# The last pass of a two-convolution block: the norm's scale applied by TensorE through a diagonal matrix

### What is the reference?

```python
def block(v, w1, b1, g1, be1, w2, b2, g2, be2):
    out = conv3x3(v, quantize_weight(w1, 8), b1)
    out = relu(batchnorm(out, g1, be1))
    out = conv3x3(out, quantize_weight(w2, 8), b2)
    out = batchnorm(out, g2, be2)           # statistics over all 32 images
    return relu(out + v)

gn = group_norm(x, groups=32)               # per image: a scale s and a bias b per channel
result = x + block(gn, ...)
```

### What does the change do?

ScalarE now writes skip_s*x + skip_b of a quarter of a pair into two banks of PSUM. TensorE adds A2*y to it, as an fp32 matmul of the sums with a 128x128 matrix that has A2 on its diagonal (GpSimd builds it from `bn_avg`, in the space of the first convolution's weights). VectorE makes one pass, max(PSUM, 0) + x, into the slot. For the pair whose sums lie in PSUM it is the other way round: ScalarE scales the sums in place, and TensorE adds skip_s*x through a second diagonal. The first pair is still done as before. The pair in PSUM moves from fourth to second place, the scratch banks of PSUM become a fourth pair of banks of `conv_ps`, 40 small matmuls run just behind the second batch norm's sums, pairs are worked in quarters and the first and last ones stored in smaller pieces, and the buffers are reloaded in an order that fits this.

```diff
--- before.py
+++ after.py
@@ -49,16 +49,18 @@
     SLOT2 = [t + SPILL if t < RES - SPILL else t - (RES - SPILL) for t in range(NP)]
 
 
-    PAIR3 = [*PAIR2[SPILL:2 * SPILL], PAIR2[NP - 1], *PAIR2[2 * SPILL:NP - 1], *PAIR2[:SPILL]]
-    SLOT3 = [*SLOT2[SPILL:2 * SPILL], None, *SLOT2[2 * SPILL:NP - 1], *SLOT2[SPILL:2 * SPILL]]
+    IN_PSUM = 1
+    RELOAD_INTO = (0, 2, 3)
+    PAIR3 = [PAIR2[SPILL], PAIR2[NP - 1], *PAIR2[SPILL + 1:NP - 1], *PAIR2[:SPILL]]
+    SLOT3 = [SLOT2[SPILL], None, *SLOT2[SPILL + 1:NP - 1], *SLOT2[SPILL:2 * SPILL]]
     FREE = SLOT2[NP - 1]
 
 
-    IN_PSUM = SPILL
-    CUTS = [[0, CH, 2 * CH, 4 * CH, 6 * CH, PIX], [0, 4 * CH, PIX]] + [[0, PIX]] * (NP - 2)
-    PARTS = [NQ + 1 if u == IN_PSUM else len(CUTS[u]) - 1 for u in range(NP)]
+    CUTS0 = [0, CH, 2 * CH, 4 * CH, 6 * CH, PIX]
+    PARTS = [len(CUTS0) - 1] + [NQ] * (NP - 1)
     FIRST = [sum(PARTS[:u]) for u in range(NP + 1)]
-    XPARTS = [PARTS[u - 4] if 4 <= u < 6 else 1 for u in range(NP)]
+    STORE_OF = [1, 1, 2, 2] + [NQ] * (NP - 6) + [2, 1]
+    XPARTS = [PARTS[0] if u == 4 else 1 for u in range(NP)]
     XCOUNT = [16 * sum(XPARTS[u % 4:u + 1:4]) for u in range(NP)]
 
     ACT_MADE = [*((t, j) for t in range(3) for j in range(1, 4)), (4, None)]
...
@@ -256,25 +263,30 @@
         def bank_of(ph, t, q, a):
 
             if (ph, t, q) == (1, NP - 1, NQ - 1):
-                return (stat_ps[:, :], wt_ps[:, :].bitcast(F32))[a]
+                return conv_ps[:, NQ - 1, a]
             return conv_ps[:, BUF[q], a]
 
-        def part_of(ap, u, k):
-
-            if u != IN_PSUM:
-                return ap[:, CUTS[u][k]:CUTS[u][k + 1]]
-            halves = ap.rearrange("p (s m) -> p s m", s=2)
-            if k < NQ - 1:
-                return halves[:, :, k * CH:(k + 1) * CH]
-            return halves[:, k - (NQ - 1), (NQ - 1) * CH:NQ * CH]
-
-        def sums_of(u, k):
-
-            if u != IN_PSUM:
-                return part_of(slots[:, SLOT3[u], 0:PIX], u, k)
-            if k < NQ - 1:
-                return conv_ps[:, BUF[k], :, 0:CH]
-            return bank_of(1, NP - 1, NQ - 1, k - (NQ - 1))[:, 0:CH]
+        def part_of(ap, u, first, stop):
+
+            if u == 0:
+                return ap[:, CUTS0[first]:CUTS0[stop]]
+            if u == IN_PSUM:
+                return ap.rearrange("p (s m) -> p s m", s=2)[:, :, first * CH:stop * CH]
+            return ap[:, 2 * first * CH:2 * stop * CH]
+
+        def banked(ap, u, k):
+
+            if u == IN_PSUM:
+                return part_of(ap, u, k, k + 1)
+            return part_of(ap, u, k, k + 1).rearrange("p (s m) -> p s m", s=2)
+
+        def sums_in(k):
+            return conv_ps[:, k, :, 0:CH]
+
+        def out_of(u):
+            return x3_buffers[u % 4] if u == IN_PSUM else slots[:, SLOT3[u], 0:PIX]
+
+        skip_diag, scale_diag = [wmat[0][:, :, :].rearrange("p t o -> p (t o)").bitcast(F32)[:, P * n:P * n + P] for n in range(2)]
 
         block = ctx.enter_context(nc.Block())
 
@@ -333,19 +345,36 @@
             sp.wait_ge(round_done[1], NQ * NP)
             sp.dma_start(x3_buffers[2], pair_view(x, PAIR3[2])).then_inc(x3_loaded[2], 16)
 
-            for u in range(NP):
-                dst = pair_view(out, PAIR3[u])
-                src = x3_buffers[3] if u == IN_PSUM else slots[:, SLOT3[u], 0:PIX]
-                for k in range(PARTS[u]):
-                    sp.wait_ge(out_ready, FIRST[u] + k + 1)
-                    sp.dma_start(part_of(dst, u, k), part_of(src, u, k)).then_inc(first_stored[u] if u <= SPILL else out_stored, 16)
-                    if u < 2:
-                        sp.dma_start(part_of(x3_buffers[u], u, k), part_of(pair_view(x, PAIR3[u + 4]), u, k)).then_inc(x3_loaded[u], 16)
-                if 1 <= u <= SPILL:
-                    n = u - 1
-                    sp.wait_ge(first_stored[n], 16 * PARTS[n])
-                    sp.dma_start(slots[:, SLOT3[n], 0:PIX], y2_spill[n]).then_inc(y2_loaded[n], 16)
-            sp.wait_ge(out_stored, 16 * (NP - 1 - SPILL))
+            def store(u):
+                for first in range(0, PARTS[u], STORE_OF[u]):
+                    stop = first + STORE_OF[u]
+                    sp.wait_ge(out_ready, FIRST[u] + stop)
+                    sp.dma_start(part_of(pair_view(out, PAIR3[u]), u, first, stop),
+                                 part_of(out_of(u), u, first, stop)).then_inc(first_stored[u] if u <= SPILL else out_stored, 16)
+                    if u == 0:
+                        sp.dma_start(part_of(x3_buffers[0], u, first, stop),
+                                     part_of(pair_view(x, PAIR3[4]), u, first, stop)).then_inc(x3_loaded[0], 16)
+
+            def wait_stored(u):
+                sp.wait_ge(first_stored[u], 16 * (PARTS[u] // STORE_OF[u]))
+
+            def reload_sums(n):
+                wait_stored(RELOAD_INTO[n])
+                sp.dma_start(slots[:, SLOT3[RELOAD_INTO[n]], 0:PIX], y2_spill[n]).then_inc(y2_loaded[n], 16)
+
+            store(0)
+            store(1)
+            reload_sums(0)
+            store(2)
+            wait_stored(IN_PSUM)
+            sp.dma_start(x3_buffers[1], pair_view(x, PAIR3[5])).then_inc(x3_loaded[1], 16)
+            store(3)
+            reload_sums(1)
+            store(4)
+            reload_sums(2)
+            for u in range(5, NP):
+                store(u)
+            sp.wait_ge(out_stored, 16 * sum(PARTS[u] // STORE_OF[u] for u in range(SPILL + 1, NP)))
 
         @block.gpsimd
         def _(pool):
@@ -399,6 +428,17 @@
                                         ALU.mult).then_inc(gn_coef_ready, 1)
 
             evacuation_scale(1)
+
+            pool.wait_ge(round_done[0], NQ * NP)
+            for n in range(2):
+                nc.gpsimd.memset((skip_diag, scale_diag)[n], 0.0).then_inc(diag_clear, 1)
+            pool.wait_ge(diag_clear, 2)
+            for diag, by, ready in ((skip_diag, skip_s[:, PAIR3[IN_PSUM]:PAIR3[IN_PSUM] + 1], 1), (scale_diag, A2, 3)):
+                pool.wait_ge(skip_coef, ready)
+                for h in range(2):
+                    half = slice(C * h, C * h + C)
+                    nc.gpsimd.tensor_scalar(diag[half, half], bn_avg[half, half], by[half], 2.0 * NP * NQ, ALU.mult,
+                                            ALU.mult).then_inc(diag_ready, 1)
 
         @block.scalar
         def _(sc):
@@ -581,23 +621,36 @@
                         evacuate(1, t, q)
 
             bn_sqrt(1)
+            def first_affine(k):
+                y = part_of(out_of(0), 0, k, k + 1)
+                nc.scalar.activation(y, y, ACT.Identity, bias=skip_b[:, PAIR3[0]:PAIR3[0] + 1], scale=A2).then_inc(u_ready, 1)
+
+            def seed(u, k):
+
+                if u == IN_PSUM:
+                    src, bias, scale = sums_in(k), bn_w[:, 1, 11:12], bn_w[:, 1, 10:11]
+                else:
+                    sc.wait_ge(out_ready, FIRST[u - 1] + k + 1)
+                    i = PAIR3[u]
+                    src, bias, scale = banked(x3_buffers[u % 4], u, k), skip_b[:, i:i + 1], skip_s[:, i:i + 1]
+                nc.scalar.activation(sums_in(k), src, ACT.Identity, bias=bias, scale=scale).then_inc(seeded, 1)
+
             sc.wait_ge(skip_coef, 3)
-            for u in range(NP):
-                if u >= 6:
-                    if u - 4 == IN_PSUM:
-                        sc.wait_ge(first_stored[IN_PSUM], 16 * PARTS[IN_PSUM])
-                    else:
-                        sc.wait_ge(out_ready, FIRST[u - 3])
-                    sc.dma_start(x3_buffers[u % 4], pair_view(x, PAIR3[u])).then_inc(x3_loaded[u % 4], 16)
-                if u >= NP - SPILL:
-                    sc.wait_ge(y2_loaded[u - (NP - SPILL)], 16)
-                bias, scale = skip_b[:, PAIR3[u]:PAIR3[u] + 1], A2
-                if u == IN_PSUM:
-                    sc.wait_ge(last_affine, 1)
-                    bias, scale = bn_w[:, 1, 11:12], bn_w[:, 1, 10:11]
-                for k in range(PARTS[u]):
-                    y = sums_of(u, k)
-                    nc.scalar.activation(y, y, ACT.Identity, bias=bias, scale=scale).then_inc(u_ready, 1)
+            first_affine(0)
+            first_affine(1)
+            sc.wait_ge(last_affine, 1)
+            for k in range(3):
+                seed(IN_PSUM, k)
+                first_affine(k + 2)
+            sc.wait_ge(kept_warm, 1)
+            seed(IN_PSUM, 3)
+            for u in range(2, NP):
+                sc.wait_ge(x3_loaded[u % 4], XCOUNT[u])
+                for k in range(NQ):
+                    if k == NQ - 1 and 6 <= u + 3 < NP:
+                        sc.wait_ge(out_ready, FIRST[u])
+                        sc.dma_start(x3_buffers[(u + 3) % 4], pair_view(x, PAIR3[u + 3])).then_inc(x3_loaded[(u + 3) % 4], 16)
+                    seed(u, k)
 
         @block.vector
         def _(dve):
@@ -938,17 +991,21 @@
             bn_stats(1, (NP - 1, 3))
             bn_coefficients(1)
 
-            for u in range(NP):
-                i = PAIR3[u]
```

(59 more changed lines are left out.)

### Where does the old version spend its time?

One profiled execution on the slowest core, in us unless ns is written; L12 is line 12 of the kernel. 1 busy time (PEld: TensorE's weight loads), 2 busy tenths in 40 slices (PEclk: granted clock), 3 DMA queues, 4 the chain that ended last, 5 costly groups with the idle time before them and its releaser, 6 DMA issues.

```text
span 535.1 us, 20532 instructions
## 1 busy us (share of the span) xinstructions
PE 392.8 (73%) x9501; PEld 351.2 (66%) x9501; DVE 462.4 (86%) x593; ACT 331.4 (62%) x350; POOL 83.3 (16%) x147
## 2 busy tenths in 40 slices
PE   3999999999999999999999999999991000000000
PEld 1899889999999787899888998888880000000000
DVE  7999989999999757988988887798877999798995
ACT  3898799999999955765555566655515923544200
POOL 2027226666551500000000000000000000000000
PEclk9999999999999999999999999999996555555555
DMA  8934874433333000143333300000066999999997
GB/s 267 358 129 132 269 265 159 181 129 131 129 135 129 8 8 6 46 171 152 129 127 128 124 2 4 4 3 4 2 244 208 355 429 381 431 429 428 432 429 318
DMA packets 21965, 99.21 MB, mean 185 GB/s; under 512 B 6520, under 2 KB 8952, under 8 KB 16504
## 3 DMA queue, kind: packets, MB, share of 16 engines
q1 hardware_dynamic: 20256, 81.55, 40.4%
q10 hardware_dynamic: 1624, 16.36, 7.2%
HBM read 61.48 MB, written 35.50 MB: 181 GB/s over the span
## 4 chain that ended last, share of the span: by engine, by line
PE 72%; DMA 14%; DVE 10%; issue 2%; ACT 1%; SPq 0%; DVEq 0%
PE conv_ps L994 70%; DMA xa<-in_x_dram 11%; DVE slots L948 4%; DVE slots L951 3%; DMA out_dram<-xa 2%; DMA slots<-in_x_dram 1%; DVE xa L951 1%; DVE conv_ps L948 1%; PE conv_ps L957 1%; ACT split L435 0%; DVE gn_tup L674 0%; PE wt_ps L994 0%; PE stat_ps L994 0%; PE conv_ps L992 0%; DVE bn_tup L775 0%
## 5 line engine op out<-in xcount | busy, mean ns | idle before, releaser
L994 PE MATMUL conv_ps<-split,wmat 64*64 64x385 f16 (+3 forms) x9144 | 377.7, 324 | 2.1 <-ACT split L435 1.4
L994 PEld LDWEIGHTS conv_ps<-split,wmat 64*64 64x64 bf16 x9144 | 339.1, 107 | 37.6 <-issue 2.3
L469 ACT ACTIVATE slots<-conv_ps,par,evac_scale 128x784 f32<-128x784 f32 x124 | 123.7, 998 | 95.3 <-PE conv_ps L994 93.4
L775 DVE BATCH_NORM_STATS2 bn_tup<-slots 128x6 f32<-128x392 f32 x166 | 81.9, 555 | 15.6 <-ACT slots L469 15.6
L600 ACT ACTIVATE slots<-slots,skip_b,bn_w 128x3136 f32<-128x3136 f32 (+3 forms) x20 | 45.8, 2340 | 47.6 <-DVE slots L951 29.9
L674 DVE BATCH_NORM_STATS2 gn_tup<-slots 128x6 f32<-128x448 f32 x112 | 61.8, 612 | 0.9 <-DMA slots<-in_x_dram 0.9
L742 DVE TENSOR_TENSOR split<-slots,split 128x3136 f16<-128x3136 f32 (+4 forms) x36 | 57.2, 1607 | 3.5 <-ACT slots L449 0.9
L744 DVE SCALAR_TENSOR_TENSOR split<-slots,split 128x3248 f16<-128x3248 f32 (+3 forms) x18 | 53.6, 2979 | 2.3
L728 DVE TENSOR_SCALAR slots<-slots,bn_w 128x3248 f32<-128x3248 f32 (+3 forms) x18 | 30.4, 1688 | 21.4 <-ACT split L427 20.9
L427 ACT ACTIVATE split<-slots,bn_w 128x3248 f16<-128x3248 f32 x14 | 43.2, 3083 | 0.0
L477 ACT ACTIVATE xa<-conv_ps,par,evac_scale 128x784 bf16<-128x784 f32 x40 | 39.7, 994 | 0.0
(11 more groups left out here) (124 smaller groups left out, 214.4 us busy)
## 6 DMA issues: line engine op xcount, KB each, us to landing
out_dram<-slots SPq DMA_DIRECT2D x13, 1568.0 KB, 15.2
slots<-in_x_dram SPq DMA_DIRECT2D x51, 392.0 KB, 5.6
split<-in_x_dram ACTq DMA_DIRECT2D x5, 1568.0 KB, 23.4
slots<-in_x_dram SPq DMA_DIRECT2D x4, 1568.0 KB, 7.3
y_spill<-slots SPq DMA_DIRECT2D x3, 1624.0 KB, 7.3
slots<-y_spill SPq DMA_DIRECT2D x3, 1624.0 KB, 7.0
y_spill<-slots SPq DMA_DIRECT2D x3, 1568.0 KB, 5.8
slots<-y_spill SPq DMA_DIRECT2D x3, 1568.0 KB, 13.5
```

Source lines behind the costliest of these rows:

```text
L469: nc.scalar.activation(dst, src, ACT.Identity, bias=bias, scale=scale, accum_out=total).then_inc(evacuated[ph], 1)
L775: ins = nc.vector.bn_stats(bn_tup[:, 2 * (n - first) + s, :], rows[s])
L994: return nc.tensor.matmul(bank[:, r0:r1, w0:w1], lhs, rows[:, top + r0:top + r1, w0 + kx - 1:w1 + kx - 1], start=n == 0 and part is hi_all ...
```

### How long did it take before?

| | |
|---|---|
| time, median of 3 runs | 537.28 us (535.6 to 537.9) |
| span of the profiled execution | 535.1 us |
| TensorE (PE) busy | 392.8 us (73%) |
| VectorE (DVE) busy | 462.4 us (86%) |
| ScalarE (ACT) busy | 331.4 us (62%) |
| GpSimd (POOL) busy | 83.3 us (16%) |
| moved to and from HBM | 61.48 MB read, 35.50 MB written |

### What happened to the run time?

About level: a run takes 0.30% less time than it did.

The kernel after the change took 535.3 us (median of 20 runs, 533.5 to 539.0), against 537.33 us before (20 runs, 535.5 to 538.8). The ratio is 0.9970, 95% interval 0.9957 to 0.9983: 2.0 us less by the medians, 1.6 by the ratio.

What follows compares the result with a forecast made beforehand. The prediction took the last pass, from about 422 us, as bound by transfers at 7.5 us a pair. About 3 us from earlier outputs and 2 from the tail made about 5 off: 532.5 us, range 526 to 546.

Steps and rivals of the forecast that it cites:

- Most of the removed work is off the critical path: Last pass: VectorE falls from 6.9 to 3.9 us a pair, but transfers take 7.5 us, so most removed work saves nothing.
- Earlier outputs win back 3 us of the 5.5 lost from 407 to 422 us: Start of the last pass, 273 GB/s with VectorE 95% busy: earlier outputs recover about 3 of 5.5 us lost transfer.
- The tail saves 2 us: End of the last pass, after 522.62 us: the last pair, chunked, needs about 10 us instead of 12.5, saving 2.
- the sum: The predicted savings at the start and end of the last pass together: about 5 us off.
- The fear of TensorE: Last pass: clock stays at 0.50 with slow fp32 records, TensorE needs 10.5 us a pair; chance of slower 0.28.
- my upper estimate: TensorE's eight fp32 matmuls a pair in the last pass, at 4 passes each: 5.3 us at full clock.
- this branch: Clock at 0.50 through the last pass: 15 pairs take 158 us against 128, about 565 us in all.

### Why was the prediction wrong?

The forecast was 532.5 us, 4.8 below the time before; measured was 535.3, 0.30% (0.17 to 0.43%) below. The direction was right, the size was not: 5 us were forecast and about 2 came.

**Main cause.** The last pass is bound by its transfers. It moves about 50 MB, and at 430 GB/s, the rate while everything has something to move, that takes 116.6 us of its 128. VectorE's pass lay beside these transfers. With that pass left out of the kernel before, with nothing in its place, the time fell by 0.17% (0.00 to 0.34%); with it left out and the last stores made small it fell by 0.19%, no more than the small stores give alone (0.17%). What the change did win came from lost transfer time, that is the length of a stretch x (1 - rate / 430): 11.5 us before and 9.2 after, counted from the moment the norm's bias for the last pass is made (407.09 us before, 406.02 after) to the end. By stretches, from one trace each: 0.7 less in the first 15 us, 0.4 more in the next 10, 1.4 less from 25 to 50 us in, 0.7 less in the last 12.

**"Most of the removed work is off the critical path": right.** From 457 to 500 us VectorE went from 36.7 to 25.4 us busy and the rate stayed at 430 GB/s. Leaving out 4.2 MB of reloads took 8.8 us (7.5 to 10.1) off the kernel before and about 10, uncertain by 2, off the changed one, against 9.8 us of transfers.

**"Earlier outputs win back 3 us of the 5.5 lost from 407 to 422 us": the step that failed.** The rate there went from 273 to 286 GB/s, 15 x 13 / 430 = 0.5 us, because the outputs that fill these microseconds are no earlier. The change leaves the first pair at two passes. Its first piece leaves for HBM 2.33 us after the bias in both kernels, and its fifth at 9.34 us before and 9.42 after. Of the 5.7 us lost before, 4.7 lie in the first 10 us after the bias (4.4 after), and 1.5 of them are a stretch in which nothing moves in either kernel: x is loaded and no output is ready. I read "VectorE 95% busy" beside a low rate as a hole that the change would close. What VectorE's pass does cost stands in the 5 us behind that, where the second pair is worked: 348 GB/s before, 403 with the pass left out of the kernel before, 0.6 us. With the first pair's first pass left out of the changed kernel too, its pieces came every 1.83 us instead of every 1.96, since VectorE then waited for ScalarE; the start lost 4.6 instead of 5.0 us, and the time did not differ from the changed kernel (ratios to before 0.9969 and 0.9970). What pieces made quickly by both engines would give was not run.

**"The tail saves 2 us": mis-sized, and measured with the wrong rule.** I compared 12.5 us from the last pair's x to the end with about 10 for its chain of work. After the change this interval is 19.8 us (512.3 to 532.1), longer: VectorE is done with the last pair at 520.0 us, and the last 12 us are stores that were waiting. In lost transfer time the tail gave 0.7, in traces that differ by up to 2 us between like kernels. Small last stores alone, in the kernel before, gave 0.17% (0.00 to 0.35%), about 0.9 us.

**What the sum did not have: 1.4 us in the middle.** From 440 to 457 us the kernel before moved 390 GB/s with its DMA engines 102% busy. I had taken a busy share of 1 for a full rate. The pair kept in PSUM was stored in rows of 1568 bytes, 1024 packets. Stored whole, in the kernel before, it gave 413 GB/s and 0.28% (0.11 to 0.46%) less time. So these rows are about half of the hole (1.5 us lost from 25 to 50 us after the bias, 0.8 with the store whole); the other half went with the new order, and its cause is open. The change does not mend these packets. It puts the pair second, so that they fall between 416 and 428 us. There the new order has its price, 394 GB/s before and 379 after from 421 to 431 us, and there VectorE's single pass seems to earn something: with the new order and two passes over larger pieces this stretch ran at 278 GB/s, and the whole kernel came out at 0.9990 (0.9973 to 1.0006) of the time before instead of 0.9970 (0.9957 to 0.9983). These intervals overlap. By the Trainium skill, "DMA: Bandwidth & Descriptors", section "Why small descriptors are slow (HBM only)", each packet has a fixed overhead of about 3 cycles beside one for every 32 bytes; for 1568 bytes that is 3 on 49, an estimate of 6% of the 3.7 us of this store, 0.2 us. The traces agree with the direction but show more, 0.7 us (1.5 lost before, 0.8 with the store whole).

**The fear of TensorE: its price was right, its condition did not come about.** An fp32 matmul of 392 columns takes 0.69 us at a granted clock of 1.00, so 5.5 us a pair; my upper estimate was 5.3. By the Trainium skill, "FP8 and Floating Point Precision", section "TensorE Precision Notes", true fp32 takes 4 passes, and the trace agrees in duration: 4 x 165 ns = 0.66. At a clock of 0.50 the 16 records of a pair follow each other every 0.65 us, 10.4 us a pair, where I had 10.5. (The forecast for this branch was 565 us; 537 + 158 - 128 is 567.) The clock fell to 0.50 when TensorE stood still (437 to 445 us) and rose again under the matmuls, and between 457 and 500 us it was 0.96. With the 40 small matmuls taken out the clock was 0.50 in the first 5 us after the bias, against 0.81, and the time was the same (0.9967 of before). With every matmul of 14 pairs doubled, 11 us a pair, the kernel took 572.4 us: that is what it costs when TensorE does set the pace.

**A cheaper way to the same.** The kernel before, with the PSUM pair stored in one piece and the last two pairs stored in halves and quarters, took 534.8 us against 537.4, ratio 0.9952 (0.9934 to 0.9969); the change has 0.9970 (0.9957 to 0.9983). The intervals overlap, so it may be better or equal, and nothing shows it to be worse, without a diagonal, without fp32 matmuls, and with VectorE at two passes.

### What carries over to other kernels?

Where transfers set the pace, account for a stretch in lost transfer time, length x (1 - rate / full rate), and ask of each edit which hole it closes; neither a busy engine beside a hole nor the latency of the last piece of work tells that. Read GB/s beside the DMA busy share: 100% busy at 390 instead of 430 GB/s can point at small rows, which here made half of the gap, and a strided store kept from an earlier layout is cheap to mend. Before building a way to take work off an engine, leave that work out and time it: here that run puts the pass at 0.17%, 0.34% at most, in the old order. And check in the trace that the outputs you expect earlier are earlier.

### What did the runs show of the hardware?

A stream of fp32 matmuls raised the granted clock. Windows of the changed kernel, where TensorE had been idle for 11.7 us up to 445.3:

```profile
437.00:445.00 8.00, 0.00 (x0) 0.00 (x0) 0.00 (x0) 0.83 (x1) 0.00 (x0) 0.50 1.00 423
...
447.00:449.00 2.00, 2.00 (x4) 1.05 (x4) 0.62 (x1) 0.97 (x2) 0.00 (x0) 0.50 1.07 455
449.00:451.00 2.00, 2.00 (x5) 1.00 (x5) 0.77 (x2) 1.01 (x1) 0.00 (x0) 0.73 1.01 433
451.00:453.00 2.00, 2.00 (x7) 1.14 (x6) 1.54 (x2) 1.09 (x2) 0.00 (x0) 1.00 0.95 408
```

0.50 is the level of 1.2 GHz and 1.00 that of 2.4. I had feared that the clock would stay low; instead TensorE was busy without a gap from 445.3 us on, and the clock came back while the transfers went on at over 400 GB/s. Each fp32 matmul also leaves two records of 492 ns (993 at most, at the low clock), which overlap; their spacing, 0.34 us at a clock of 1.00 and 0.65 at 0.50, is what counts.
